# A new order of stages in an expert layer, and constant products ahead of TensorE's waits

### Which function is being tuned?

```python
# first feed-forward layer: experts
weights, indices = _gate(xt, gate_w)          # softmax, best groups, best 4 of 16
c = c.at[jnp.arange(T)[:, None], indices].add(weights)
h1 = jnp.einsum('td,edi->tei', xt, w1)
h3 = jnp.einsum('td,edi->tei', xt, w3)
a = jax.nn.silu(h1) * h3
y = jnp.einsum('tei,eid,te->td', a, w2, c)
z = jax.nn.silu(xt @ ws1) * (xt @ ws3) @ ws2
return (y + z).reshape(shape)
...
# second attention: bit_linear is an RMS norm, a rounding to 8 bits and a product with ternary weights
q = bit_linear(x, wq).reshape(B, N, Q_HEADS, HEAD_DIM)
k = bit_linear(y, wk).reshape(B, S, KV_HEADS, HEAD_DIM)
v = bit_linear(y, wv).reshape(B, S, KV_HEADS, HEAD_DIM)
...
attn = jax.nn.softmax(scores, axis=-1)
out = jnp.einsum('bhgns,bhsd->bhgnd', attn, v)
...
out = (out - mu) * jax.lax.rsqrt(var + LN_EPS) * ln_gamma + ln_beta
return bit_linear(out, wo)
...
# second feed-forward layer
xr = mu_r * x + (1.0 - mu_r) * x_prev
xk = mu_k * x + (1.0 - mu_k) * x_prev
r = jax.nn.sigmoid(jnp.einsum('btc,dc->btd', xr, W_r))
k = jnp.einsum('btc,dc->btd', xk, W_k)
k_act = jnp.square(jax.nn.relu(k))
out = r * jnp.einsum('btc,dc->btd', k_act, W_v)
```

### Which lines change?

In phase 1 the stages of a group take other places: the splitting of the later experts' weights comes two experts later, the context's quantisation (`qc`) at experts 5, 6, 8 and 9 instead of 2 to 5, the three steps of the normalisation at experts 0, 1 and 4 instead of 5, 6 and 7, the quantisation of the next phase at 10 to 13 instead of 8 to 11, the transpositions at 7 and the logits at 8 instead of 8 and 9, and the gate from 9 instead of 10.

SyncE's queue waits for the first two coefficient transfers before it goes on to the last expert weights, and loads the next context after the last coefficient pair instead of the fifth.

A new function, `keep_going`, issues products of two constants, each 128 rows by 512 columns in bf16, into the bank that the following stage overwrites. It stands ahead of a wait in front of the stages `xt` (ten products; only in phase 3 and in the last part of phase 2), `xqt` and `cqt` (six each), `q` and `kt` of phase 2 (six for each sequence), `oqt`, `k` and `vv` (ten for each group) and `to` (four for each sequence, in the last part of every attention from phase 2 on).

```diff
         for e in range(NE0):
-            if part == "first" and AHEAD + e < NE0:
-                order.append(("w", AHEAD + e))
+            if part == "first" and 2 <= e < 2 + NE0 - AHEAD:
+                order.append(("w", AHEAD + e - 2))
             order += hidden(e + 3)
-            if 2 <= e < 6:
-                order.append(("qc", e - 2))
-            if 5 <= e < 5 + len(dve):
-                order.append(dve[e - 5])
+            if e in (5, 6, 8, 9):
+                order.append(("qc", (5, 6, 8, 9).index(e)))
+            if e in (0, 1, 4):
+                order.append(dve[(0, 1, 4).index(e)])
+            if 10 <= e < 7 + len(dve):
+                order.append(dve[e - 7])
+            if e == 7:
+                order += pe[0:2]
             if e == 8:
-                order += pe[0:2]
-            if e == 9:
                 order += pe[2:]
-            if following == 1 and 10 <= e < 10 + GATES[1]:
-                order.append(("gate", e - 10))
+            if following == 1 and 9 <= e < 9 + GATES[1]:
+                order.append(("gate", e - 9))
...
                 spread_pair(0, 1)
+                sp.wait_ge(spread_in[0], 16)
+                sp.wait_ge(spread_in[1], 16)
             sp.wait_ge(d_full, st.d("wo", GB - 1) + 1)
...
-                        if two == 4 and i + 1 < NG:
+                        if two == 7 and i + 1 < NG:
...
+            def keep_going(bank, times):
+
+                for _ in range(times):
+                    pe.matmul(bank[:, :], identb[:, :], causal[:, :, :], start=True, stop=True, skip_group_check=True)
+
...
                         if kt == 0:
+                            if ph == 3 or (ph, st.part) == (2, "last"):
+                                keep_going(bank, 10)
                             pe.wait_ge(xn_ready, st.normalised())
...
                     elif stage in ("xqt", "cqt"):
 
-                        bank = open_a(st, *key)[:, :].bitcast(BF16).rearrange("p (k n) -> p k n", k=KT)
+                        whole = open_a(st, *key)
+                        keep_going(whole, 6)
+                        bank = whole[:, :].bitcast(BF16).rearrange("p (k n) -> p k n", k=KT)
...
                         bank = open_a(st, *key)
+                        keep_going(bank, 6)
                         if b == 0:
                             pe.wait_ge(a_done, st.a_drained("cqt", n))
...
                         bank = open_d(st, *key)
+                        if st.part == "last":
+                            keep_going(bank, 4)
                         pe.wait_ge(a_done, st.a_drained("av", b, n))
...
                         bank = open_a(st, *key)
+                        keep_going(bank, 6)
                         pe.wait_ge(d_done, st.d_drained("kv", b, n))
...
+                        whole = open_a(st, *key)
+                        keep_going(whole, 10)
+                        bank = whole[:, :].bitcast(BF16).rearrange("p (k n) -> p k n", k=KT)
                         pe.wait_ge(tail_ready, st.tailed(at[0]) + 1)
...
                         if f == 0:
+                            keep_going(bank, 10)
                             pe.wait_ge(mix_ready, st.i + 1)
...
                         bank = open_d(st, *key)
+                        if half == 0:
+                            keep_going(bank, 10)
                         pe.wait_ge(kact_ready, st.i + 1)
```

### What did one profiled run look like?

The page is one execution under the profiler, slowest core; times in us unless marked ns, Lnnn a source line. Parts: engine busy times, 40 slices in busy tenths (PEclk is TensorE's granted clock), DMA queues, the critical chain, the costliest instruction groups (busy, mean ns, idle before and its releaser), DMA issues.

```text
span 1549.5 us, 30602 instructions
## 1 busy us (share of the span) xinstructions
PE 1337.2 (86%) x11514; PEld 1123.8 (73%) x11538; DVE 935.4 (60%) x2077; ACT 580.1 (37%) x1043; POOL 478.5 (31%) x553
## 2 busy tenths in 40 slices
PE   5899999998769989899886776589998889987997
PEld 4677787877658878778665654368887677766997
DVE  5763828377485665567468765856565355543774
ACT  3261624326333232322254542125552265542222
POOL 0260524328362322323425542311110031110332
PEclk9899999999889999999877866899998999996998
DMA  5100000020310112111310000000000000000000
GB/s 197 55 2 1 15 0 14 1 89 1 123 65 27 48 55 69 54 47 63 113 60 2 1 1 1 0 1 16 27 14 1 0 15 15 14 1 1 14 14 28
DMA packets 20412, 48.88 MB, mean 32 GB/s; under 512 B 4760, under 2 KB 11680, under 8 KB 19040
## 3 DMA queue, kind: packets, MB, share of 16 engines
q1 hardware_dynamic: 20320, 47.64, 8.8%
HBM read 45.40 MB, written 2.23 MB: 31 GB/s over the span
## 4 chain that ended last, share of the span: by engine, by line
PE 36%; issue 32%; DVE 14%; POOLq 5%; POOL 5%; ACT 3%; DVEq 3%; DMA 1%; SPq 0%; ACTq 0%
PE s_pair L970 6%; PE d_bank L970 6%; PE a_bank L970 5%; PE t_pair L970 3%; PE t_pair L1249 2%; PE s_pair L1249 2%; PE s_pair L1089 2%; POOLq L928 2%; PE d_bank L1089 2%; DVE work_q L1880 1%; DVE xn L1704 1%; POOLq L828 1%; PE t_pair L1133 1%; DVE work_k L1889 1%; PE s_pair L1125 1%
## 5 line engine op out<-in xcount | busy, mean ns | idle before, releaser
L1779 DVE TENSOR_REDUCE cmxs<-s_pair 128x8 f32<-128x1024 f32 x96 | 117.2, 1220 | 66.9 <-PE s_pair L1125 65.6
L1133 PE MATMUL t_pair<-work_q,work_k 32*128 32x128 f32 x1536 | 154.6, 320 | 0.0
L1125 PE MATMUL s_pair<-work_k,work_q 32*128 32x256 f32 x768 | 118.7, 430 | 35.5 <-DVE cmxs L1779 18.6
L842 POOL TENSOR_TENSOR work_k_r<-work_k,work_k_r 128x512 fp32r<-128x512 f32 x56 | 74.3, 1327 | 187.7 <-ACT work_k_r L1516 187.7
L1133 PEld LDWEIGHTS t_pair<-work_q,work_k 32*128 32x128 f32 x1536 | 129.6, 207 | 2.3
L1125 PEld LDWEIGHTS s_pair<-work_k,work_q 32*128 32x128 f32 x768 | 76.9, 204 | 51.4 <-issue 36.4
L821 POOL TENSOR_TENSOR rstds<-nv,minus_half 128x4 f32<-128x4 f32 x31 | 33.2, 1069 | 256.8 <-DVE nv L1690 256.7
L871 POOL TENSOR_TENSOR prob<-prob,rden 128x512 f32<-128x512 f32 x64 | 66.5, 1039 | 97.3 <-DVE rden L1796 96.7
L1516 ACT ACTIVATE work_k_r<-work_k 128x512 fp32r<-128x512 f32 x56 | 35.4, 632 | 162.3 <-DVE work_k L1889 135.2
L1130 PE MATMUL t_pair<-c_hi 12*128 12x128 bf16 x768 | 89.8, 230 | 1.8 <-ACT c_hi L1440 1.6
L906 POOL TENSOR_TENSOR c_hi<-cmxs,ones 128x16 bf16<-128x16 f32 x48 | 10.8, 225 | 201.8 <-DVE cmxs L1779 201.5
(11 more groups left out here) (543 smaller groups left out, 4279.5 us busy)
## 6 DMA issues: line engine op xcount, KB each, us to landing
x_hi<-coef_rows SPq DMA_DIRECT2D x16, 512.0 KB, 3.8
c_hi<-coef_rows SPq DMA_DIRECT2D x16, 512.0 KB, 3.9
ctxT<-in_ctxT SPq DMA_DIRECT2D x12, 512.0 KB, 3.5
w_ffn<-in_w SPq DMA_DIRECT2D x3, 1024.0 KB, 9.2
w_ffn<-in_w SPq DMA_DIRECT2D x1, 2304.0 KB, 8.3
work_v<-in_ctx SPq DMA_DIRECT2D x4, 512.0 KB, 4.1
w_ffn<-in_we SPq DMA_DIRECT2D x1, 2048.0 KB
out<-x SPq DMA_DIRECT2D x4, 512.0 KB, 2.9
```

Source lines behind the costliest of these rows:

```text
L842: pool.tensor_tensor(act_lo[e % 4], act0[:, e % 2, :], act_hi[e % 4].bitcast(F32), ALU.subtract).then_inc(act_split, 1)
L1125: mm_s = pe.matmul(s_pair[:, e, f * 256:(f + 1) * 256].rearrange("p (e k) -> p e k", e=2), qT[strip(r), f, seq], kTm[strip(r), f, :, seq], ...
L1133: mm_t = pe.matmul(t_pair[:, e, m * P:(m + 1) * P], kTm[strip(r), f, m % 2, seq_t], qT[strip(r), f, seq_t], start=False, stop=True)
L1779: dve.tensor_reduce(cmxs[:, j // 2 % 2, 2 * (j % 2):2 * (j % 2) + 2, :], s_pair[:, :, :].rearrange("p e (m k) -> p e m k", m=4), AX.X, ALU.max
```

### How fast was the old version?

| | before |
|---|---|
| median of 3 runs | 1547.59 us (1544.02 to 1547.7) |
| the profiled execution: its time, its span | 1551.23 us, 1549.5 us |
| granted TensorE clock, mean of that execution | 0.913 |
| TensorE (PE) busy | 1337.2 us, 86% of the span |
| TensorE weight loads (PEld) busy | 1123.8 us, 73% |
| VectorE (DVE) busy | 935.4 us, 60% |
| ScalarE (ACT) busy | 580.1 us, 37% |
| GpSimd (POOL) busy | 478.5 us, 31% |

### What happened to the run time?

The kernel now needs 0.78% more time.

| | before | after |
|---|---|---|
| median (4 runs each) | 1547.4 us (1544.02 to 1547.7) | 1558.58 us (1557.36 to 1560.08) |
| the profiled execution: its time, its span | 1551.23 us, 1549.5 us | 1558.15 us, 1556.4 us |
| mean granted TensorE clock | 0.913 | 0.953 |
| TensorE busy | 1337.2 us | 1393.7 us |
| VectorE busy | 935.4 us | 926.5 us |

The ratio is 1.0078, with a 95% interval of 1.006 to 1.0095: slower by 0.8%, or 11.2 us by the medians. The two profiled executions are 6.9 us apart, since that of the kernel before was 3.8 us slower than the median of its kernel. The kernel is slower although its clock is higher.

The account below looks back on a forecast made before the run. TensorE was taken to set the pace in the expert layer, VectorE in the second attention after the change. The sum was 1547.6 - 30 - 6 + 2 = about 1514 us, with a range of 1494 to 1537.

Parts of the forecast that it names:

- The expert layer: First expert layer: 25 of 32 us of TensorE waits go and the clock gives back some 5 us; minus 30 us.
- The second attention: Second attention: filler fits, but VectorE then holds the pace and filler lengthens the chain; minus 6 us.
- "fit": Second attention: some 60 us of filler goes into 48 us idle time plus 38 us that the clock frees.
- the other side: Second attention: filler ahead of every query product and every transposition lengthens the chain from slot to slot; no separate size.
- VectorE would hold the pace: Second attention: VectorE, busy 133.1 us with many short dependent steps, sets the pace once the filler fits.
- The second feed-forward layer: Second feed-forward layer: 120 products (25 us) fill 23 us of idle time; no gain taken.
- the products of the later attentions: Last steps of later attentions: four products ahead of each output transposition add 1 to 3 us.
- The way to a slower kernel: Clock stays low, 450 products take 0.4 us each, mostly on the chain, expert waits only move: about 1565 us; slower 0.06.
- The cost of one product: Second attention: about 300 constant products there cost an estimated 0.2 us each.

### Why was the prediction wrong?

The main cause of the measured outcome: the constant products lie on TensorE's own path, mostly ahead of stages that had no wait or a shorter one than the products take, and cost about 30 us, more than the 21 us that the new order gains. With the order alone the kernel took 1528.3 us, against 1549.3 us for the kernel before on the same chip; with the products alone and the old order it took 1579.6 us. The products form 70 unbroken stretches, and after 66 of them TensorE went on to real work within 0.1 us: whatever it might have waited for was ready by then. The whole change took 1558.6 us, where 1514 us was forecast with a range of 1494 to 1537.

- **The expert layer, forecast at 30 us less: right in direction, but only two thirds of it came.** It went from 365.5 to 345.1 us. With the normalisation early in VectorE's queue the wait for the tokens was gone, 21.8 us. I had expected 25 of the 32 us of waits to go, which needs a part of those for the gate coefficients too; they did not shrink: 10.5 us in three waits before, 13.0 us in three after. The clock gave little: TensorE's busy time fell by 2.6 us and not by 5. Idle time fell by 17.8 us (from 37.1 to 19.3), and the two make the 20.4 us. What the single moves of the order, SyncE's new waits and the later context load do by themselves was not tried.
- **The second attention, forecast at 6 us less: it took 21.6 us more, and this step failed.** That the clock would rise was right: from 0.73 to 0.94. The step that failed was the sentence that some 60 us of constant products "fit" into 48 us of idle time plus 38 us that the clock frees. It compared totals of a stretch and did not ask where the idle time lay. The forecast did name the other side, that products ahead of every query product and every transposition lengthen the chain from slot to slot, but gave it no price. Of 49 us of idle time in the attention, 31.7 us were ahead of the score products, nearly all in waits for VectorE and ScalarE, against 1.1 us ahead of the transpositions of queries and keys and none listed ahead of the query products. Six products at each of these run whether or not there is anything to wait for, and only part of the later waits shrinks by them: those ahead of the score products went from 31.7 to 21.3 us. The balance: 304 products in the attention at about 0.215 us each are 65.4 us. TensorE's other work shrank from 141.5 to 114.6 us, 26.9 us freed by the clock. Its idle time shrank from 49.4 to 32.5 us, so 16.9 us were absorbed. So the 38 us from the clock came out as about 27 and the 48 us of idle time as 16.9. The rest, 65.4 - 26.9 - 16.9 = 21.6 us, is what the attention grew by; the balance closes by the way it is drawn up and is no proof by itself. (The products that ran at the half clock took longer than 0.215 us, so the freed part is a lower bound and the split is approximate.)
- **That VectorE would hold the pace there: wrong.** Its two main waits for TensorE grew from 40.4 to 62.6 us. In three sequences at full clock TensorE was busy 24.88 of 25.04 us with the products and 17.86 of 20.50 us without, while VectorE went from 18.5 busy of 20.5 us to 17.9 of 25.0: they made TensorE the bound. With twelve products instead of six it was busy 32.8 of 32.8 us.
- **The second feed-forward layer, forecast at no change: 6.0 us more** (79.1 to 85.1 us). About 114 products, 24.5 us; 10.1 us of idle time absorbed, 8.4 us freed by the clock. The forecast set the products against the sum of the idle time here too. TensorE's waits there came in single groups (the longest, 8.9 us, once), and the products come in all four.
- **One to three us for the products of the later attentions: about right where it could be seen.** The third attention, with ten products of the last group before it and sixteen in it, took 3.5 us more. Everything after it took 3.7 us less in the profiled execution (368.6 us before and 364.9 after, up to VectorE's last sum). That part is not shown to be the products' doing: of the kernels with none there the order alone took 369.2 us, and the one with twelve products ahead of the query products and the transpositions 364.4 us.
- **The way to a slower kernel, given at about 1565 us and 6 in 100,** named the right path, filler on the chain, but tied it to a clock that stays low, and did not say how 450 products of 0.4 us, 180 us, come to so little. The clock rose, and the filler was still on the chain.

Runs say how much of it is which. The products ahead of the query products and the transpositions, alone, cost 13.2 us over the order alone; the others alone cost 14.8 us, and all together 30. Twelve instead of six at the first two stages added another 36.5 us to the attention, 0.19 us for each product.

The cost of one product, put at 0.2 us, was estimated well. At full clock six more at each of two stages made a sequence 10.93 us long instead of 8.34, or 0.216 us for each. The Trainium skill, in "TensorE: Matmul & The Clock Gate", section "Wait — 56ns, not 53.3ns?", states 215.7 ns from start to start for 512 columns at the full clock, and this run agrees.

### What carries over to other kernels?

Products that only keep the clock up are not free because the engine has idle time somewhere. By these traces they belong ahead of the stage at which the trace shows the wait, no longer than that wait, and where the clock is at its lower level; no run here tried products at such places alone. Ahead of stages that do not wait, three sequences at full clock lost 4.5 us to the first 36 products, 0.13 us each, and the next 36, with no idle time left to fill, cost their full time, 0.22 us each. A clock that rises from 0.73 to 0.94 is no gain in itself: count the microseconds of real work that it frees against the microseconds that are put in. And when a change has two independent parts, price them apart: here a total of 11 us more was one part that gained 21 us and one that lost 30.

### What did the runs show of the hardware?

The granted clock rose with products whose results nobody reads as it does with real work. With the same real work in the second attention it was 0.72 with the order alone, 0.85 with the constant products everywhere but ahead of the query products and the transpositions of queries and keys, 0.90 with six ahead of each of these two and none elsewhere, and 0.94 with all of them. More is not always higher: twelve instead of six at these two stages left it at 0.89. The Trainium skill, in "TensorE: Matmul & The Clock Gate", section "Part 1: The HAM clock gate (the "warmup" mystery)", says that the default state is throttled and activity releases it; the first four of these clocks agree.

What I had not expected is how little came back with the clock at the start of the attention. At the half clock its first three sequences took 23.7 us. Without products ahead of the query products and the transpositions, but with those ahead of the transpositions of the quantised tokens and context, they ran at a mean clock of 0.65 and took 22.1 us. At the full clock, with six products at both stages, they took 21.4 us. VectorE, ScalarE and GpSimd were busy about as long at the half clock (13.8, 8.9 and 6.8 us) as at the full one (13.5, 9.5 and 6.7 us). How long these sequences take at the full clock with no constant products in them, no run shows.
